# Counting units behind each row of sum matmuls, TensorE's rounds without a loop, and later first bias and splits

**Profiler page.** How to read it: one execution, slowest core, us unless ns; L and a number is a source line. 1 busy time by engine, 2 the same in 40 slices (tenths; PEclk the granted TensorE clock), 3 DMA queues, 4 the chain that set the end, 5 groups by cost and what they waited for, 6 DMA issues and landing times.

```text
span 1972.4 us, 37260 instructions
## 1 busy us (share of the span) xinstructions
PE 1721.0 (87%) x13554; PEld 1472.7 (75%) x13554; DVE 1314.3 (67%) x2669; ACT 1115.8 (57%) x2030; POOL 132.4 (7%) x127
## 2 busy tenths in 40 slices
PE   0754788888888888888887899999999999999998
PEld 0533577677677677677776899988888888888887
DVE  5967777677677677677766777785555555555554
ACT  5645644454354354444442777767666676666665
POOL 4674000000000000000002000000000000000000
PEclk9775699999999999999998999999999999999999
DMA  6553736445454454554646010110000000000000
GB/s 203 157 175 105 132 76 119 92 92 117 78 106 102 82 116 88 95 117 84 122 80 180 12 30 30 32 37 12 12 1 12 11 12 1 11 12 1 12 11 11
DMA packets 364936, 137.06 MB, mean 69 GB/s; under 512 B 322711, under 2 KB 360655, under 8 KB 364780
## 3 DMA queue, kind: packets, MB, share of 16 engines
q1 hardware_dynamic: 359180, 118.31, 27.7%
q0 software_dynamic: 5600, 16.44, 2.7%
HBM read 43.10 MB, written 12.92 MB: 28 GB/s over the span
## 4 chain that ended last, share of the span: by engine, by line
PE 76%; ACT 8%; DVE 6%; issue 4%; POOL 3%; DMA 2%; SPq 1%; ACTq 0%; DVEq 0%
PE psum L984 26%; PE psum L1064 26%; PE psum L1078 14%; PE psum L967 8%; ACT counts L762 6%; POOL win L604 2%; DMA x_sb<-in_x_dram 1%; POOL blk_i L596 1%; ACT vring L776 1%; DVE h_lo L1560 1%; PE psum L1002 1%; DVE hot_lo L1408 1%; DVE acc L1441 0%; PE psum L1033 0%; DVE stats L1225 0%
## 5 line engine op out<-in xcount | busy, mean ns | idle before, releaser
L762 ACT ACTIVATE counts<-psum 128x392 bf16<-128x392 f32 x800 | 357.4, 495 | 443.7 <-PE psum L967 432.5
L984 PE MATMUL psum<-vring,turned 128*128 128x258 f16 x4102 | 523.6, 278 | 28.5 <-issue 17.5
L1560 DVE TENSOR_TENSOR h_lo<-relu_out,h_hi 128x512 fp32r<-128x512 f32 (+1 forms) x416 | 272.2, 659 | 324.9 <-ACT h_hi L844 322.8
L842 ACT ACTIVATE relu_out<-psum,bn_cols 128x512 f32<-128x512 f32 (+1 forms) x416 | 314.3, 755 | 285.2 <-PE psum L1064 284.8
L984 PEld LDWEIGHTS psum<-vring,turned 128*128 128x128 bf16 x4102 | 396.6, 99 | 92.9 <-issue 22.8
L1420 DVE TENSOR_TENSOR acc<-acc,psum 128x774 f32<-128x774 f32 (+1 forms) x221 | 204.6, 928 | 255.5 <-PE psum L984 254.9
L967 PE MATMUL psum<-hot_hi,hot_lo 128*128 128x98 bf16 x3200 | 249.0, 214 | 105.7 <-ACT counts L762 95.2
L844 ACT ACTIVATE h_hi<-psum,bn_cols 128x512 fp32r<-128x512 f32 (+1 forms) x416 | 312.1, 750 | 0.0
L967 PEld LDWEIGHTS psum<-hot_hi,hot_lo 128*128 128x128 bf16 x3200 | 180.7, 100 | 169.2 <-ACT counts L762 126.0
L1408 DVE TENSOR_TENSOR hot_lo<-wide_lo,iota_lo 128x1024 bf16<-128x1024 bf16 x400 | 273.4, 683 | 3.7 <-PE psum L967 2.0
L1408 DVE TENSOR_TENSOR hot_hi<-wide_hi,iota_hi 128x800 bf16<-128x800 bf16 x400 | 226.9, 567 | 0.0
(11 more groups left out here) (172 smaller groups left out, 1755.0 us busy)
## 6 DMA issues: line engine op xcount, KB each, us to landing
values_scratch<-vs SPq DMA_DIRECT2D x7, 906.5 KB, 5.1
x_sb<-in_x_dram SPq DMA_DIRECT2D x7, 896.0 KB, 9.6
vring<-values_scratch SPq DMA_DIRECT2D x12, 516.0 KB, 3.8
xn<-in_x_dram SPq DMA_DIRECT2D x10, 512.0 KB, 3.8
out_dram<-acc SPq DMA_DIRECT2D x10, 512.0 KB, 3.0
turned<-counts SPq DMA_TRANSPOSE x293, 2.7
w_raw<-in_L_ffn_W_dram SPq DMA_DIRECT2D x16, 256.0 KB, 4.5
w_raw<-in_L_ffn_Wo_dram SPq DMA_DIRECT2D x8, 256.0 KB, 6.3
```

Source lines behind the costliest of these rows:

```text
L762: act.activation(counts[par][:, :, u * UC:(u + 1) * UC], src, ACT.Copy).then_inc(cnt_ps_free, 1)
L842: act.activation(relu_out[layer][m][:, 0:n * P], psum[:, 2 * layer + m, 0:n * P], ACT.Relu, bias=shift, scale=scale)
L984: last = pe.matmul(psum[:, 2 + SUM_N * ((slot + par) % 2) + r, 0:VW], turned_of(tile, par, first + r), vring[par][:, tile, half * VW:(half ...
L1560: dve.tensor_tensor(h[1][:, m, 0:n * P], relu_out[l][m][:, 0:n * P], h[0][:, m, 0:n * P].bitcast(f32), ALU.subtract).then_inc(h_ready[l], 1)
```

**Timings so far.**

| quantity | value |
|---|---|
| median, three runs | 1974.88 us |
| profiled execution, its span | 1974.34 us, 1972.4 us |
| TensorE matmul busy, VectorE, ScalarE | 87%, 67%, 57% |
| L984 sum matmuls | x4802 (4102 from `turned`, 700 from `other`) |
| L967 counting matmuls | x3200 |
| L762 ScalarE copy of a unit | x800, 495 ns each |
| L1408 VectorE hot_lo, hot_hi | x400 each, 683 and 567 ns |
| L1420 VectorE take of a slot | x221, 928 ns |
| busy from 600 to 800 us | TensorE 170.5, VectorE 142.1, ScalarE 94.1 us; granted clock 0.98 |
| the same, share of the DMA engines | 0.50 |

**Task.**

```python
# x (6250, 256), 200000 edges (src, dst) sorted by dst
neigh = layernorm(x)[dst_of_edge]            # edge_index = stack([src, dst]): row = src, col = dst
h = relu(neigh @ W1 + b1)                    # 256 -> 128
w = sigmoid(h @ W2 + b2)
num = segment_sum(neigh * w, row, 6250)
den = segment_sum(w, row, 6250)
x = x + where(den > 0, num / max(den, 1e-12), 0)

f = layernorm(x)                             # then 8 dense experts, mixed by a softmax
r = softmax(f @ Wr + br)
h = relu(bn1(f @ W1[e] + b1[e])); h = relu(bn2(h @ W2[e] + b2[e])); y = h @ Wo[e] + bo[e]
x = x + sum_e r[:, e] * y
```

**Modification.** On TensorE, `stream` is now called for each row, with 49 steps instead of 17, and the units it yields are issued behind that row's 8 matmuls. The slot's sum is still reported after its last row, ahead of the units behind this row. VectorE and ScalarE keep the 17 steps. TensorE's 13 rounds are written out; VectorE and ScalarE keep their loops. In the first chunk of the experts the bias, its transposed weights and what is prepared for the next chunk come one expert later, on all three engines. GpSimd's weight splits of experts 2 and 3 wait for the first normalised rows.

```diff
-        def stream(slot, per_pair, ahead):
-            for i in range(2 * per_pair * slot // SPR, 2 * per_pair * (slot + 1) // SPR):
+        def stream(at, steps, per_pair, ahead):
+            for i in range(2 * per_pair * at // steps, 2 * per_pair * (at + 1) // steps):
                 yield divmod(i + ahead, per_pair)
...
+        def wait_first(prev):
+            return 1 if prev is None else 0
...
             for e in range(LATE_W):
                 pool.wait_ge(w_hi, e + 1)
+                if e >= 2:
+                    pool.wait_ge(xn2_ready, 1)
...
# TensorE: sums()
-                last.then_inc(sum_ps, 1)
+                    if r == n - 1:
+                        last.then_inc(sum_ps, 1)
+                    for later, u in stream(first + r, NHI, NU, AHEAD):
+                        if 2 * known(q) + 2 + later < NPAIR:
+                            count(2 * q + 2 + later, u)
...
# TensorE: body() of a round
                     sums(q, par, slot, tiles)
-                    for later, u in stream(slot, NU, AHEAD):
-                        if 2 * known(q) + 2 + later < NPAIR:
-                            count(2 * q + 2 + later, u)
-            rounds(pe, body)
+            for q in range(NQ):
+                body(q, q % 2, min(QT, NT - q * QT))
...
# TensorE: step() of the experts; ScalarE and VectorE alike
-                if prev is None and e == 0:
+                if prev is None and e == 1:
                     prep_wt(cur)
                     prep_bias(cur)
                 if nxt is not None:
-                    if e == 1:
+                    if e == 1 + wait_first(prev):
                         prep_tp(nxt)
-                    if e == 2:
+                    if e == 2 + wait_first(prev):
                         prep_route(nxt)
...
# VectorE: step()
+                if prev is None and e == 1:
+                    dve.wait_ge(y_read, 4)
+                    prep_bias(cur)
+                    dve.wait_ge(bias_read, 2)
```

More of the change, by code:

```diff
@@ L795, in body @@
                         widen(2 * q + 4, 0)
-                    for later, u in stream(slot, NU, AHEAD):
+                    for later, u in stream(slot, SPR, NU, AHEAD):
                         if 2 * known(q) + 2 + later < NPAIR:
@@ L860, in step @@
                 relu(1, cur, e)
-                if nxt is not None:
+                if prev is None:
                     if e == 1:
[L863 to L869, removed]
                         prep_wt(cur)
@@ L872, in step @@
                         round_weights(LATE_W + 2 + e)
+                if nxt is not None:
+                    if e == 1 + wait_first(prev):
+                        prep_rows(nxt)
+                    if e == 3 + wait_first(prev):
+                        prep_exp(nxt)
+                    if e == 4 + wait_first(prev):
+                        prep_wt(nxt)
                 if isinstance(cur[0], int) and (cur[0], e) in DEV_AT:
@@ L1106, in step @@
                 if nxt is not None:
-                    if e == 1:
+                    if e == 1 + wait_first(prev):
                         prep_tp(nxt)
-                    if e == 2:
+                    if e == 2 + wait_first(prev):
                         prep_route(nxt)
-                    if e == 4:
+                    if e == 4 + wait_first(prev):
                         prep_wt(nxt)
-                    if e == 5:
+                    if e == 5 + wait_first(prev):
                         prep_bias(nxt)
@@ L1535, in body @@
                     take_sum(q, par, slot)
-                    for later, op in stream(slot, HOT_OPS * NCG, hot_ahead):
+                    for later, op in stream(slot, SPR, HOT_OPS * NCG, hot_ahead):
                         if 2 * known(q) + 2 + later < NPAIR:
@@ L1604, in step @@
                         prep_norm(nxt)
-                    if e == 1:
+                    if e == 1 + wait_first(prev):
                         prep_rest(nxt)
-                    if e == 2:
+                    if e == 2 + wait_first(prev):
                         prep_softmax(nxt)
-                    if e == 3:
+                    if e == 3 + wait_first(prev):
                         prep_weights(nxt)
-                    if e == 5:
+                    if e == 5 + wait_first(prev):
                         prep_bias(nxt)
-                if prev is None and e == 0:
-                    prep_bias(cur)
-                    dve.wait_ge(bias_read, 2)
                 if prev is None and LATE_W + e < N_EXP:
```

**Forecast.** TensorE was taken to set the pace in the rounds. Terms 50 + 20 - 5 + 5 = 70 us, somewhat more if VectorE stalls less: 1974.9 - 77 = 1898 us, range 1865 to 1930.

**After the run.** The kernel now needs 3.3% less time.

The changed kernel takes 1909.26 us (median of four runs, 1907.43 to 1911.18) against 1975.36 us for the kernel before on the same chip: ratio 0.9666, 95% interval 0.965 to 0.9683. The change gives 66 us where 77 were forecast. The profiled execution took 1909.55 us; its span is 1907.6 us. Of the kernel before, one execution of seven beside the first four experiments ran in a slower state (2574.12 us at a granted clock of 0.649), so they are compared with the median of the other six, 1972.7 us.

The account below looks back on a forecast made before the run.

Parts of the forecast that it names:

- counting behind each row: Counting rounds: one or two units behind every 8 sum matmuls save about 100 us, VectorE takes back 50; net 50 us.
- the loop's back edges: TensorE's loop: four jumps at nearly 7 us, 27 in all; counted as 20 because VectorE and ScalarE keep their loops.
- a longer program: TensorE's written-out rounds: the program must be fetched once more for every round, charged at 5 us.
- the later first bias: Start of the experts: one expert later, its 3.43 us wait for ScalarE should be gone; 5 us gained.
- 7 more on top: Whole kernel: somewhat more than the summed 70 us if VectorE's stalls are shorter than counted, making 77.
- The waits on ScalarE vanish: Counting rounds: a row of 8 sum matmuls (0.9 us) outlasts a copy (0.495 us), so 81.1 us of waits vanish.
- What those waits were worth: Counting rounds: with late starts of the fourth unit, 0.55 us per slot, about 100 us over 11 rounds.
- What VectorE gives back: Behind the next slot's first row: TensorE stalls for operands, seven slots per round, 4.5 us per round, 50 in all.
- The splits: GpSimd's weight splits of the experts: delaying them leaves VectorE alone; nothing counted.
- The strongest way to slower: TensorE's rounds: straight-line program starves it of instructions, 0.8 us per slot over ten rounds, 135 us; about 2010 us.

Follow-up runs that it names:

- the first four experiments: Kernel before with row-wise counts alone, 1949.91 us, or TensorE's rounds written out alone, 1949.95; changed kernel with operands before the take, 1809.52, or experts' part undone, 1914.76.

**Why the prediction was right in its sum and where its steps missed.**

The forecast was 1898 us (1865 to 1930), from four terms: 50 us net from counting behind each row, 20 for the loop's back edges (the jumps from the end of the loop to its start), 5 against for a longer program, 5 for the later first bias, and 7 more on top. Measured: 1909.26 us, 66 us less than before instead of 77. The direction and the range held. The main cause of the measured gain is in the rounds of counting and summing, which went from 860.6 to 795.8 us: four back edges of TensorE's loop at 6.9 us each vanished, and each of the ordinary rounds fell from 68.2 to 65.6 us. It is only so little per round because a wait on ScalarE was traded for a wait on VectorE.

By terms: with everything but the experts' part in, the kernel took 1914.8 us, 58 us less than before. The back edges make 28 of these, so counting behind rows brought about 30, whatever the longer program costs included, where the forecast had 50 and then 5 against. The experts' part brought 5 to 7. That the sum came within 11 us owes something to luck: the rows less the longer program were put some 15 us too high and the 7 us on top did not come, the back edges were put 8 us too low, and the 5 us for the experts came from another place than forecast.

- **The waits on ScalarE vanish.** Right. They went from 81.1 to 1.1 us in the rounds. Two PSUM banks and copies of 0.495 us could not feed four units in a row, and a row of 8 matmuls (0.89 us) between the units hides a copy.

- **What those waits were worth.** Too low. The forecast said 100 us over all counting rounds. A unit without waits costs 0.18 us and a row 0.89 us, so an undisturbed round is estimated at 55.1 us against the 68.2 us measured before: 13 us per round, about 144 us over 11 rounds.

- **What VectorE gives back.** The mechanism was right, the size was off by more than half: 50 us forecast, 92.5 us of waits measured (101 of them), and in the measure of the rounds 10.5 us each above the undisturbed 55.1, about 115 us over 11. The forecast looked for the stall behind the next slot's first row, seven times a round and 4.5 us in sum, and that is nearly what came: six times, 4.3 us. It overlooked the second unit behind the slot's own last row, where not even a row of sums lies between: there, three times a round, TensorE stood still for 1.36 us while VectorE took the sum (0.96 us) and then made the operand, another 4.1 us. So a round gained 2.6 us where the forecast had about 4.5.

- **That it is VectorE's order and not its throughput** was shown by swapping the two in the changed kernel, operands first and the take behind them. The round fell from 65.6 to 56.6 us and the kernel to 1809.5 us, against 1972.7 for the kernel before: the swap alone is worth about 100 us, more than the whole change.

- **The back edges.** 6.9 us each was right (4.4 us of idle time and 2.5 us of a slow clock behind it), but the discount from 27 to 20 for VectorE's and ScalarE's own loops was not needed: with TensorE written out and nothing else changed, all rounds took the same 68.5 us, edges of the other engines included. These cost nothing at TensorE; that they pass while it still has work before it is the likely reason, and no run tested it. The clock is part of the price: TensorE at full clock, 4.38 us idle, then a granted clock of 0.50 (1.2 GHz) for 5.3 us.

- **Fetching the longer program.** 5 us against, because the program would have to be fetched once more for every round. The profile's instruction queue moved less, not more: 1.88 MB with TensorE's rounds written out, 2.06 MB with its loop. Written out alone, the time fell by 23 us where the edges are worth 28, and its rounds are 0.3 us longer than in the loop; so a cost of about 3 us stands beside the gain in that kernel, whatever its cause. With the counts behind rows it is the other way round: 66.7 us per round in the loop, 65.6 written out. So the two main parts, 23 us each alone, gave 58 together. The 12 us on top of the two single gains are, within 1 us, 1.4 us in each of ten rounds less 3 us because the back edges cost 24.7 instead of 27.7 us with the counts behind rows. Why a row-wise round is longer inside the loop was not separated.

- **The later bias.** The step that failed outright. The 5 us came, but not from there. The bias's wait fell only from 3.4 to 1.4 us, and the waits for split hidden values in the experts grew by as much, from 6.9 to 9.0; from the first expert matmul on, the kernel gained 0.8 us. The splits, for which the forecast counted nothing, carry it: with their delay alone taken back the kernel took 1915.4 us, with all of the experts' part taken back 1914.8. They had run on GpSimd just where VectorE, in the last round, holds up the sums for a short chain of small operations. Two of these, on 128x3 elements, took 2.69 and 3.05 us beside the splits and 0.17 and 0.16 us without them, and TensorE's wait behind them was 9.2 instead of 3.8 us, which is the 5.4 us by which the spans differ (1913.0 and 1907.6). Both slowed operations ended within 0.1 us of the end of a split. The Trainium skill (SBUF — State Buffer, Who interferes with whom) states that VectorE and GpSimd share a pair of ports as an exclusive lock, and that a VectorE instruction with two inputs in SBUF contends with a GpSimd instruction that reads SBUF. The trace agrees: a product of two 128x3 operands took 3.05 us beside splits of 3.4 us, and ended with them. Whether they meet depends on the timing of the last round: in the profiled execution with only TensorE's rounds written out, the splits started 2 us behind the chain's first operation, the chain kept its 0.17 and 0.16 us, and the wait was 3.8 us without any delay in the program.

- **The strongest way to slower**, a straight-line program that starves TensorE of instructions, did not occur: the rounds were 65.6 us each with the DMA engines 56% busy over them.

**What to carry to other kernels.**

When work is spread finely on one engine, follow the producer of its operands through the same slots, down to the unit behind the last row: a short operation ahead of the producer in an in-order queue stood behind 92 us of waits here, and putting it behind gave about 100 us. Price a loop's back edge as the idle time plus what the clock needs to come back, from the rows on both sides of it. And a gain "at the start of a stage" is to be looked for also in the stage before it, if one of the moved operations ran there.

**What the runs showed of the hardware.**

- A back edge of TensorE's two-round loop cost 4.4 us of idle time (4.12 to 4.45 in the four), and 5.3 us at the 1.2 GHz level behind it. Back edges of VectorE's and ScalarE's loops in the same place cost the kernel nothing.
- A VectorE operation on 128x3 elements can take 19 times as long (3.05 against 0.16 us) beside a GpSimd subtraction of 128x1536 elements.
- Switching between sum matmuls of 258 columns and counting matmuls of 98 columns after every row cost nothing visible: 0.89 us per 8 and 0.18 us per 4, wherever no wait stands between them; 24 sum matmuls without a switch took 2.68 us from start to start (700.45 to 703.13 before), 0.89 us per 8.
- Two changes that gave 23 us each alone gave about 58 together: with counts behind rows a round is 1.1 us shorter when TensorE's program is written out, with counts behind slots 0.3 us longer.
